# Head sum and residual sum of the last three attention groups on GpSimd; the first routing's counts in the gates' PSUM bank, and its places computed behind the eighth group

## The diff under test

`mix` of groups 6, 7 and 8 is issued by GpSimd, behind its last gather; VectorE waits on `x2_ready` for it. In the first routing, the counts by expert go to PSUM bank 6, in which the gate logits are, at TensorE's step 46 in place of bank 1 at step 50; VectorE then computes the block ends and the places in its step 48, between the weighting of group 7 and `stats_z` of group 7, and the slots in step 52, between the weighting of group 8 and `stats_z` of group 8. The experts of the first blocks are read at step 55.

```diff
-COUNT0_AT = 50
+COUNT0_AT = 46
+PAST0_AT = 50
 HOTS0_AT = 55
+POOL_MIX = 3
...
+            def mix(g):
+                n = GROUPS[g]
+                a, b = STARTS[g], STARTS[g + 1]
+                pool.wait_ge(xt_used, g + 1)
+                pool.wait_ge(x2_ready, g)
+                link(pool.tensor_tensor(parts_g[:, 0:n, 0:2], parts_g[:, 0:n, 0:2], parts_g[:, 0:n, 2:4], ALU.add))
+                link(pool.tensor_tensor(mixed[:, 0:n], parts_g[:, 0:n, 0], parts_g[:, 0:n, 1], ALU.add))
+                pool.wait_ge(x_loaded[g], 16)
+                own = x2_all[:, a:b, :].rearrange("p n (h d) -> p n h d", h=HEADS)
+                each_head = mixed[:, 0:n].rearrange("p n (o d) -> p n o d", o=1).to_broadcast([P, n, HEADS, DH])
+                pool.tensor_tensor(own, own, each_head, ALU.add).then_inc(x2_ready, 1)
+
+            for g in range(NG - POOL_MIX, NG):
+                mix(g)
             pool.wait_ge(parts_ready, 1)
...
                 if s == COUNT0_AT:
-                    pe.wait_ge(turned_copied, T)
+                    count_rows(6, 0)
+                if s == PAST0_AT:
+                    pe.wait_ge(past_ready, 1)
+                    pe.matmul(bank[6][:, P:P + EARLY_BLOCKS], ones[0:2 * E, :], past0[:, 0:EARLY_BLOCKS], start=True,
+                              stop=True).then_inc(expert_counted, 1)
...
+                if g > NG - POOL_MIX:
+                    dve.wait_ge(x2_ready, g)
                 dve.tensor_tensor(parts_g[:, 0:n], xt[:, u, 0:n, 0:C].rearrange("p n (h d) -> p n h d", h=HEADS),
                                   inner(weight_of[:, 0:n], n, HEADS, DH), ALU.mult).then_inc(xt_used, 1)
...
-                    if g is not None and not (g == last - 1 and stage in (mix, stats_z)):
+                    if g is not None and not (g == last - 1 and stage is stats_z) and not (g >= NG - POOL_MIX and stage is mix):
                         stage(g)
-                    if g == last - 1 and stage is weigh:
-                        mix(g)
...
+                if s == COUNT0_AT + 2:
+                    full_blocks()
+                    ends_to_columns(ends0, past0, 2 * E)
+                    place(part0)
+                    place_beyond(part0)
                 if s == ENDS[last]:
                     stats_z(last - 1)
                     variance(last)
...
-                if s == COUNT0_AT + 2:
-                    full_blocks()
-                    ends_to_columns(ends0, past0, 2 * E)
-                if s == COUNT0_AT + 3:
-                    place(part0)
-                    place_beyond(part0)
-                if s == COUNT0_AT + 4:
+                if s == COUNT0_AT + 6:
                     slots_of(part0, 0)
                     slots_of(part0, 1)
                     parts_of(part0)
+                if s == HOTS0_AT:
+                    experts_at(0, FIRST, bank[6][:, P:P + FIRST])
...
-            experts_at(0, FIRST, bank[1][:, P:P + FIRST])
```

More of the change, by code:

```diff
@@ L769, in _ @@
                 if s == COUNT0_AT:
-                    pe.wait_ge(turned_copied, T)
-                    pe.wait_ge(xt_kept, T)
[L772 to L776, removed]
+                    count_rows(6, 0)
[3 more added lines that the diff above has]
+                              stop=True).then_inc(expert_counted, 1)
+                if s == HOTS0_AT + 2:
+                    pe.wait_ge(xt_kept, T)
                 if HOTS0_AT + 2 <= s:
@@ L1192, in full_blocks @@
                 dve.wait_ge(counts_done, 1)
-                link(dve.tensor_copy(cnt_i[:], bank[1][:, E:2 * E]))
+                link(dve.tensor_copy(cnt_i[:], bank[6][:, E:2 * E]))
                 dve.tensor_scalar(left_i[:], cnt_i[:], P - 1, None, ALU.bitwise_and)
@@ L1203, in full_blocks @@
                 dve.tensor_scalar(beyond[:], beyond[:], -1.0, float(P), ALU.add, ALU.mult)
-                link(dve.scalar_tensor_tensor(out=offset_of[:], in0=offset_of[:], scalar=float(P), in1=bank[1][:, 0:E], op0=ALU.mult,
+                link(dve.scalar_tensor_tensor(out=offset_of[:], in0=offset_of[:], scalar=float(P), in1=bank[6][:, 0:E], op0=ALU.mult,
                                               op1=ALU.add))
```

## The computation

```python
xn = layernorm(x)
xt = (xn @ weight).reshape(-1, 4, 64)
alpha = softmax(leaky_relu(xt[src] . attn_l + xt[dst] . attn_r, 0.01), axis=heads)
tmp = einsum('nh,nhd->nd', alpha[:n], xt[dst[:n]])      # head sum
x = x + broadcast(tmp to all 4 heads)                   # residual sum
z = layernorm(x)
logits = z @ gate_w + gate_b                            # 16 experts
top2, idx = top_k(logits, 2);  w = softmax(top2)
moe = sum_k w[k] * (relu(z @ w1[idx_k] + b1) @ w2[idx_k] + b2)
x = x + layernorm(z + moe) * gamma + beta
```

## The kernel as it stood

| | us |
|---|---|
| median of 3 runs (lowest to highest) | 678.77 (670.64 to 680.53) |
| the profiled execution, its own time | 671.96 |
| its span from first to last instruction | 670.2 |
| TensorE matmul busy | 590.0 (88%) |
| VectorE busy | 389.1 (58%) |
| GpSimd busy | 396.8 (59%) |
| ScalarE busy | 248.0 (37%) |

### Profiler output for the unedited kernel

One profiled execution on the slowest core, in us unless ns is written; L12 is line 12 of the kernel. 1 busy time (PEld: TensorE's weight loads), 2 busy tenths in 40 slices (PEclk: granted clock), 3 DMA queues, 4 the chain that ended last, 5 costly groups with the idle time before them and its releaser, 6 DMA issues.

```text
span 670.2 us, 15488 instructions
## 1 busy us (share of the span) xinstructions
PE 590.0 (88%) x3826; PEld 533.8 (80%) x3827; DVE 389.1 (58%) x1309; ACT 248.0 (37%) x736; POOL 396.8 (59%) x478
## 2 busy tenths in 40 slices
PE   3789989977654999999999999999998999998592
PEld 3678878876533999999999899989998989898482
DVE  3288877899893533555444222222224889887495
ACT  1346557643510232232232232322323456554250
POOL 7777777870083455665555666566665777675232
PEclk9999889977555999999999999999999999998798
DMA  4476774642933424445563556656447688784652
GB/s 126 135 265 199 264 248 145 202 136 76 306 122 99 163 74 140 129 141 183 170 195 124 166 166 208 207 196 211 143 120 226 218 270 266 256 267 143 248 212 85
DMA packets 55083, 121.47 MB, mean 181 GB/s; under 512 B 8344, under 2 KB 20063, under 8 KB 54496
## 3 DMA queue, kind: packets, MB, share of 16 engines
q1 hardware_dynamic: 40320, 81.26, 36.7%
q0 software_dynamic: 14688, 39.34, 18.7%
HBM read 111.65 MB, written 26.48 MB: 206 GB/s over the span
## 4 chain that ended last, share of the span: by engine, by line
PE 48%; issue 9%; DVE 7%; POOL 6%; DMA 3%; POOLq 0%; DVEq 0%; ACT 0%; SPq 0%
PE bank L805 22%; PE bank L818 22%; PE bank L794 3%; DMA multi<-z_rows,g_idx 3%; POOL moe_rows L643 2%; POOL multi L636 2%; DVE multi L1271 1%; POOL y_rs L677 1%; PE bank L861 1%; DVE zT_sd L1272 1%; DVE parts_g L1272 1%; POOL g_idx L634 1%; DMA w_all<-moe_rows 0%; DVE bn L1122 0%; POOL early_rs L661 0%
## 5 line engine op out<-in xcount | busy, mean ns | idle before, releaser
L945 ACT ACTIVATE hT<-bank,b_cols 128x128 f32<-128x128 f32 x416 | 118.7, 368 | 272.7 <-PE bank L805 272.7
L805 PEld LDWEIGHTS bank<-zT,z_group 128*128 128x128 f32 x1664 | 202.3, 193 | 9.3 <-issue 2.9
L805 PE MATMUL bank<-zT,z_group 128*128 128x128 f32 x1664 | 205.8, 277 | 3.4 <-issue 2.2
L818 PE MATMUL bank<-w_all,hT 128*128 x832 | 199.5, 383 | 4.1 <-issue 4.1
L818 PEld LDWEIGHTS bank<-w_all,hT 128*128 128x128 f32 x832 | 150.8, 191 | 23.4 <-issue 6.6
L636 POOL DMA_INDIRECT multi<-z_rows,g_idx x104 | 111.7, 1074 | 79.5 <-POOL g_idx L634 67.0
L643 POOL DMA_INDIRECT moe_rows<-parts_g,s_idx x104 | 109.3, 1051 | 81.5 <-issue 42.4
L600 POOL DMA_INDIRECT w_all<-in_x_dram,src_dst x98 | 114.5, 1168 | 30.5 <-issue 28.8
L1414 DVE COPY zT<-bank 128x256 f32<-128x256 f32 x104 | 44.1, 424 | 126.6 <-PE bank L794 126.5
L1423 DVE TENSOR_TENSOR parts_g<-bank,b_all 128x256 f32<-128x256 f32 x104 | 44.2, 425 | 89.4 <-PE bank L818 81.6
L704 PE MATMUL bank<-w_gnn,zT_sd 128*128 128x260 f32 x196 | 62.2, 444 | 11.5 <-ACT zT_sd L887 8.2
(11 more groups left out here) (207 smaller groups left out, 645.4 us busy)
## 6 DMA issues: line engine op xcount, KB each, us to landing
z_group<-in_L_ffn_w_dram SPq DMA_DIRECT2D x104, 512.0 KB
w_all<-in_L_ffn_w_dram SPq DMA_DIRECT2D x16, 512.0 KB, 6.9
multi<-moe_rows SPq DMA_DIRECT2D x14, 512.0 KB, 5.4
x_all<-in_x_dram SPq DMA_DIRECT2D x6, 768.0 KB, 5.3
z_rows<-z_group SPq DMA_DIRECT2D x6, 768.0 KB, 4.2
w_all<-moe_rows SPq DMA_DIRECT2D x3, 1024.0 KB, 11.7
out_dram<-parts_g SPq DMA_DIRECT2D x21, 128.0 KB, 1.7
b_all<-in_L_ffn_b_dram SPq DMA_DIRECT2D x1, 2048.0 KB, 8.8
```

Source lines behind the costliest of these rows:

```text
L805: mm = pe.matmul(bank[2 + u][:, f * P:(f + 1) * P], w1_sb[:, t.c % 2, k, f * P:(f + 1) * P], zT_in[:, u, k * P:(k + 1) * P], start=(k == 0 ...
L818: mm = pe.matmul(bank[4 + u][:, 0:C], hT[:, u, f * P:(f + 1) * P], w2_all[:, bass.ds(e, 1), f * C:(f + 1) * C].rearrange("p o c -> p (o c) ...
L945: a = act.activation(hT[:, u, f * P:(f + 1) * P], bank[2 + u][:, f * P:(f + 1) * P], ACT.Relu, bias=b1_cols[:, bass.ds(e * FC + f, 1)])
```

## Timing with the edit

Slower: a run takes 1.6% more time than it did.

| | before | after |
|---|---|---|
| median of 10 runs (lowest to highest), us | 679.03 (667.78 to 693.37) | 681.84 (680.01 to 686.65) |
| ratio, 95% interval | | 1.0164 (1.0114 to 1.0215) |
| span of the profiled execution, us | 670.2 | 681.0 |
| table of tokens ready on VectorE, at us | 206.46 | 216.00 |
| from the statistics of tile 43 to that table, us | 66.0 | 78.3 |

The medians lie only 0.4% apart and the ratio says 1.6%, because the ratio leaves out runs over 1.5% above a kernel's fastest: that keeps all ten runs of the changed kernel and only the quickest four before. The interval reaches over 2%, so it stays open on which side of 2% the loss lies. The kernel before spreads over 26 us and the changed one over 7; the part on the prediction comes back to that.

A forecast was written before the change was run, and what follows sets the result against it. VectorE was taken to set the pace up to the table of tokens: +10 + 1 - 5.2 = about 5 to 6 us later; with earlier runs' median near their spread's upper end, 682 us was forecast, range 673 to 690.

The forecast's parts named there:

- group 6's sum stands behind the gathers, and VectorE stalls for it: Head of VectorE's step 44: sum asked for at 146.0 us, ready near 156 us, so a stall of about 10 us.
- The pace of GpSimd: Group 6's sum on GpSimd, behind its last gather: taken as twice VectorE's time, 6.6 us, plus some semaphore steps.
- Taking group 6's sum off VectorE brings nothing: Group 6's sums lie ahead of 140.45 us, where VectorE waits for a gather anyway, so removing them gains nothing.
- Two sums removed, 5.2 us back in full: VectorE up to the table of tokens: removing group 7's sums (3.3 us) and group 8's (estimated 1.9 us) saves 5.2 us.
- the places and slots cover GpSimd's sums: Reordered VectorE routing work, about 6 and 4 us, was to roughly cover GpSimd's sums of groups 7 and 8.
- About 1 us of waits: VectorE: perhaps 1 us of waiting left open for GpSimd's sums of groups 7 and 8 and for the ScalarE guess.

## Afterwards

### Why the prediction was right in its number and wrong in its sum

The time forecast was 682 us and the median came to 681.84 us, but the forecast change was 5 to 6 us, where the measured ratio of 1.0164 is 11 us and the stretch up to the table of tokens grew by 12.3 us. Direction and main cause held, the sum did not: it lacks 6.5 us for VectorE instructions that GpSimd's additions hold up. That the median fits is luck.

All stretches here run on VectorE from the statistics of tile 43 to the table of tokens, for which the gather of the first expert block waits: 66.0 us before the change, 78.3 us after.

**The main cause: group 6's sum stands behind the gathers, and VectorE stalls for it (right).** GpSimd issues its list in order; its last gather ended at 146.7 us, and the sum behind it was ready at 153.1 us. VectorE had reached the statistics of that sum at 143.2 us and idled for 10.03 us; TensorE's transposes waited for the same sum. With group 6's sum alone on GpSimd the stretch was 76.7 us, with none there and the same new order of the routing 67.0 us; with only groups 7 and 8 there 68.3 us. So group 6 costs 9.7 to 10.0 us. The forecast said about 10, from 146 to 156 us; both ends came some 3 us earlier in the execution measured.

**The pace of GpSimd (right).** It was taken as twice VectorE's time, 6.6 us for six tiles; it took 6.4 us, and the largest addition 3.42 us against 1.76 us. The Trainium skill, GPSIMD Engine Reference, section 3.1 Elementwise — side-by-side cycle accounting, lists such an addition at 2,048 elements as 1.96 times slower than on VectorE; the trace agrees, with 1.94 at 1,536 elements.

**Taking group 6's sum off VectorE brings nothing, as VectorE waits there for a gather anyway (right).** VectorE waited 3.33 us for the gather of tile 43 instead. With the sum of group 6 back on VectorE it had no such wait, and came to tile 43 at 137.89 us against 137.67 us.

**Two sums removed, 5.2 us back in full (wrong), because the places and slots cover GpSimd's sums (wrong).** This is the step that failed. The forecast let VectorE work at its own speed beside GpSimd and allowed 1 us for waits. In the trace the work meant to cover the sums did not run beside them: a scan over 16 columns took 3.40 us in place of 0.19 us and ended 0.04 us after GpSimd's addition, two integer instructions took 1.15 and 0.96 us in place of 0.17 and 0.18 us, and a cast 1.71 us in place of 0.19 us. The four together took 6.5 us more than before, and those 6.5 us are the missing term. They belong to GpSimd's additions: with the same order and the same PSUM bank but all sums on VectorE the scan took 0.19 us again. And with only groups 7 and 8 on GpSimd and VectorE made to wait for group 7's sum before that work, the stretch was 69.3 us, only 0.9 us more than with the overlap. Counted right, groups 7 and 8 on GpSimd lose 2.3 us (68.3 against 66.0 us) where a gain of over 4 us was put in.

The Trainium skill, SBUF — State Buffer, section Who interferes with whom, describes this: VectorE and GpSimd share one pair of ports as an exclusive lock; a VectorE instruction with two SBUF inputs contends for it with a GpSimd instruction that reads SBUF, and so can a copy, cast or `tensor_scalar` that runs in a two-port mode, and of two that contend the one issued later waits for the whole of the other. The trace agrees: the scan has two SBUF inputs and the other three are a `tensor_scalar` and two casts, and all four end with a GpSimd instruction, while a cast from PSUM (0.16 us) and a reduction of one SBUF input (0.62 us) that started beside additions kept their times. No row shows the ports or the mode themselves, so that this lock is the cause is the page's account and not shown by a run. By that rule group 7's sum could hide only VectorE work with at most one SBUF input and outside the two-port modes.

**About 1 us of waits, for ScalarE's guess (the first value of 1/sqrt) and for the sums (right in size).** The new order alone lengthened the stretch by 1.0 us, and one more wait of 0.58 us for the guess is part of that. With it the sum is 10.0 + 1.0 + 6.5 - 5.2 = 12.3 us.

**The range held the median by luck: two errors offset each other.** The loss of the stretch was put at half its size, and only 3.2 us of it were laid on the 678.8 us that were the median before. And it was set against the median of a kernel whose own runs spread over 26 us, as if each run lost the same. But a run in which VectorE comes late loses little: with 12 us of work put into VectorE's list at step 30, the stretch behind group 6's weighting was 69.9 us without the change and 72.2 us with it, against 70.7 and 82.4 us without that work. The late VectorE found group 6's sum finished (158.2 us, asked for at 160.3 us). So the quick runs lose most, and the lower end rises, from 667.8 to 680.0 us as measured. An estimate from these figures: if the change lifts every run of the kernel before to at least 667.8 + 12.3 = 680.1 us and adds 2.3 us to those that are later than that, the median becomes 681.3 us (measured 681.84) and the highest run 695.7 us (measured 686.65). The median fits, the upper end does not. The mechanism is shown in the traces; that lateness of this kind makes up the spread of the kernel before is argued, and why the changed kernel had no run above 687 us stays open. The times of the two kernels with VectorE made late have intervals too wide to tell.

### What to carry to other kernels

Before work goes to an engine that looks idle, look for when in its list it can start: an engine whose share is low over the span may still be the last to finish what stands ahead in its list, and then the new work is late by that distance. (Group 6's sum put between the last gathers in place of behind them was not tried.) And the small VectorE instructions that were to fill the time of GpSimd's additions were no filler; what is to hide a GpSimd sum has to be work that shows its usual duration beside one in a trace. A loss of this kind appears as long instructions, not as idle time, so compare the durations of the same instruction, and not only the waits.

### What the runs showed of the hardware beyond this

A VectorE instruction of 16 columns can last as long as the GpSimd instruction beside it: 3.40 us against 0.19 us. It works the other way round too when VectorE's instruction starts first. With VectorE made late, its addition `logits<-w_all,bg` started at 152.95 us, 0.11 us ahead of GpSimd's addition into `mixed`, and took its usual 0.62 us; GpSimd's took 1.39 us, where the same one takes 1.00 us in the changed kernel. There the product `hit * w_all` started at 187.58 us, ahead of the GpSimd addition at 187.74 us, and took 0.62 us, the addition 1.32 us. A second such product started 0.18 us before the end of that addition and took 0.66 us.

A part of the spread arises in the first 60 to 90 us. The timeline of TensorE in two experiments, both from code that the kernel before has as well, first that in which only groups 7 and 8 were on GpSimd:

```profile
27.16 1.14 PE L720 MATMUL bank<-w_gnn,zT_sd 128*128 128x260 f32 x4 [0.68 <-ACT zT_sd L903]
29.81 1.14 PE L720 MATMUL bank<-w_gnn,zT_sd 128*128 128x260 f32 x4 [0.68 <-ACT zT_sd L903]
```

and then that in which VectorE waited for group 7's sum, whose early part is the same program:

```profile
26.99 2.10 PE L720 MATMUL bank<-w_gnn,zT_sd 128*128 128x260 f32 x4 [0.68 <-ACT zT_sd L903]
31.36 2.10 PE L720 MATMUL bank<-w_gnn,zT_sd 128*128 128x260 f32 x4 [0.67 <-ACT zT_sd L903]
```

The same four matmuls took 2.10 us up to those that started at 57.6 us in the second, and a tile needed 4.4 us in place of 2.65 us; VectorE waited 14.4 us for ScalarE's first guess, against 4.1 us, and reached tile 43 at 148.4 us against 137.9 us. In the profiled execution of the kernel before, the long form ends with the matmuls at 18.3 us; in that of the kernel before with the added VectorE work it still stood at 85.4 us. The listed granted clock is 1.00 (the 2.4 GHz level) in that stretch of both, so these rows don't say what held the matmuls back.
